# Order of the opening loads and two row buffers for h1 in a transformer layer on eight cores

## The edit

Chunks of W_k are all issued by SP directly after the first two tiles of x. The transposes of tiles 0 and 1 and the loads of b1 follow them, where before b1 came first and the transposes stood between the third and the fifth chunk. POOL waits for the sixth W_k chunk to land before it issues its first load; W_q is then one transfer instead of two halves around W_v. h1 gets two row buffers, taken in turn by all tiles, so that `h1(t)` waits for the transpose of tile t-2 instead of t-1. The room comes from kf, the turned k, which has one buffer instead of two; ACT waits for the scores of the tile before. The loads of gamma and beta wait for the last of the Q products, one product later than before.

```diff
-    wqa = at("wqa", O_WQA, [8, 512], BF16)
-    wqb = at("wqb", O_WQB, [8, 512], BF16)
+    wq = at("wq", O_WQA, [8, 1024], BF16)
...
-    h1t = at("h1t", O_H1T, [1024], BF16)
+    h1t = [at("h1t0", O_H1T, [1024], BF16), at("h1t1", O_KF + 2048, [1024], BF16)]
...
-    kf = at("kf", O_KF, [2, 8, 128], BF16)
+    kf = at("kf", O_KF, [8, 128], BF16)
...
         def q_half(i):
...
-            if i < 1:
-                PE.wait_ge(s_qld[i + 1], 16)
+            if i < 0:
+                PE.wait_ge(s_qld, 16)
...
         def h1(t):
             A.wait_ge(s_r1, t + 1)
             if t >= 2:
-                A.wait_ge(s_h1tp[(t - 1) % 2], 16 * ((t - 1) // 2 + 1))
-            A.activation(out=h1t1[:] if t == 1 else h1t[:], in_=slot(t), func=AF.Identity,
+                A.wait_ge(s_h1tp[t % 2], 16 * (t // 2))
+            A.activation(out=h1t[t % 2][:], in_=slot(t), func=AF.Identity,
...
         def kf_out(t, g):
             A.wait_ge(s_ktr, 2 * t + g + 1)
-            A.copy(out=kf[:, t % 2, 4 * g:4 * g + 4, :],
+            if t >= 1:
+                A.wait_ge(s_sc, 2 * t)
+            A.copy(out=kf[:, 4 * g:4 * g + 4, :],
...
         for t in range(2):
             SP.dma_start(out=xs[:, t], in_=rows(x_h, t)).then_inc(s_xld[t], 16)
+        for kk in range(8):
+            SP.dma_start(out=kst[:, kk],
+                         in_=wqkv_h[kk * 128:(kk + 1) * 128, 1024:2048]).then_inc(s_kld[kk], 16)
+        for t in range(2):
+            h1_tp(t)
         SP.wait_ge(s_cst, 1)
         for g in range(4):
             SP.dma_start(out=b1w[32 * g:32 * g + 1].rearrange("p (c n) -> p c n", c=2),
...
-        for kk in range(8):
-            if kk in (3, 4):
-                t = kk - 3
-                SP.wait_ge(s_h1, t + 1)
-                SP.dma_start_transpose(out=h1f[:, 0, :, t, :], in_=(h1t, h1t1)[t][:]
-                                       ).then_inc(s_h1tp[t], 16)
-            SP.dma_start(out=kst[:, kk],
-                         in_=wqkv_h[kk * 128:(kk + 1) * 128, 1024:2048]).then_inc(s_kld[kk], 16)
...
-        GP.dma_start(out=wqa, in_=wsrc[:, :, 0:512]).then_inc(s_qld[0], 16)
+        GP.wait_ge(s_kld[5], 16)
+        GP.dma_start(out=wq, in_=wsrc[:, :, 0:1024]).then_inc(s_qld, 16)
         GP.dma_start(out=wv, in_=wsrc[:, :, 2048:3072]).then_inc(s_vld, 16)
-        GP.dma_start(out=wqb, in_=wsrc[:, :, 512:1024]).then_inc(s_qld[1], 16)
         for kk in range(8):
             GP.dma_start(out=wost[:, kk], in_=wo_h[kk * 128:(kk + 1) * 128, :]
                          ).then_inc(s_old[kk], 16)
...
-        GP.wait_ge(s_Q, 2 * (T - 1))
+        GP.wait_ge(s_Q, 2 * T)
```

More of the change, by code:

```diff
@@ L118, in build @@
     b1lo = at("b1lo", O_SBD, [1024], BF16)
-    h1t1 = at("h1t1", O_V, [1024], BF16)
     gsb = at("gsb", O_WK, [4096], F32)
@@ L208, in build @@
     s_old = [sem(f"wo_loaded{i}") for i in range(8)]
-    s_qld, s_vld = [sem("wqa_loaded"), sem("wqb_loaded")], sem("wv_loaded")
+    s_qld, s_vld = sem("wq_loaded"), sem("wv_loaded")
     s_kc, s_oc = sem("wk_centred"), sem("wo_centred")
@@ L323, in q_half @@
             n = nQ(i)
-            p, wt = (i + 1) // 2, (wqb if i % 2 == 0 else wqa)
+            p, m0 = (i + 1) // 2, 4 * (1 - i % 2)
             hf = h1f[:, p % 2].rearrange("p k a n -> p k (a n)")
-            if i < 1:
-                PE.wait_ge(s_qld[i + 1], 16)
+            if i < 0:
+                PE.wait_ge(s_qld, 16)
             for r in range(2):
@@ L335, in q_half @@
                         mi = PE.matmul(pair(n)[:, m * 256:(m + 1) * 256],
-                                       lhsT=wt[:, kk, m * 128:(m + 1) * 128], rhs=hf[:, kk, :],
+                                       lhsT=wq[:, kk, (m0 + m) * 128:(m0 + m + 1) * 128], rhs=hf[:, kk, :],
                                        start=(kk == 0), stop=(kk == 7), skip_group_check=True)
@@ L346, in scores @@
                 mi = PE.matmul(pair(n)[:, a:a + 128],
-                               lhsT=kf[par * 64:par * 64 + 64, t % 2, j, :],
+                               lhsT=kf[par * 64:par * 64 + 64, j, :],
                                rhs=q_of(t, j)[par * 64:par * 64 + 64],
@@ L979, in h1_tp @@
                 SP.wait_ge(s_V, 4 * (t // 2) - 4)
-            SP.dma_start_transpose(out=h1f[:, (t // 2) % 2, :, t % 2, :], in_=h1t[:]
+            SP.dma_start_transpose(out=h1f[:, (t // 2) % 2, :, t % 2, :], in_=h1t[t % 2][:]
                                    ).then_inc(s_h1tp[t % 2], 16)
```

## The computation

```python
def _linear_attn(x, W_qkv, W_o):      # 16 heads of 64, chunks of 64 rows
    q, k, v = split(x @ W_qkv)
    k = _layernorm_noaffine(k)        # for each head
    # scan over chunks with a 64x64 state S for each head:
    #   y = S q + tril(q k^T) v ;  S = S + v^T k
    return y @ W_o
def ffn(x):                           # 1024 -> 4096 -> 1024
    h = layernorm(x) * gamma + beta
    h = gelu(qlinear(h, w1, b1))      # weights ternary by their mean |w|,
    return qlinear(h, w2, b2)         # rows rounded to 8-bit integers
x = x + _layernorm(_linear_attn(_layernorm(x), W_qkv, W_o))
x = x + _layernorm(ffn(_layernorm(x)))
```

## The kernel as it stood

| | |
|---|---|
| time, median of 3 runs | 1606.2 us (1605.7 to 1608.01) |
| the profiled execution's own time | 1602.83 us |
| its span, slowest core (2) | 1601.3 us (cores 1591.7 to 1601.3) |
| granted TensorE clock, cores | 0.982 to 0.986 |
| PE busy | 1459.8 us, 91% |
| DVE, ACT, POOL busy | 1116.3, 662.8, 282.3 us |
| PE busy, 0 to 60 us | 3.87 us |
| PE busy, 60 to 100 us | 31.52 of 40 us |
| PE busy, 100 to 200 us | 77.11 of 100 us |
| PE busy, 200 to 600 us | 92.14 to 96.92 of each 100 us |
| PE busy, 800 to 1600 us | 791.75 of 800 us |
| DMA, 0 to 60 us | 235 GB/s |

### Profiler output for the unedited kernel

The page is one execution under the profiler, slowest core; times in us unless marked ns, Lnnn a source line. Parts: engine busy times, 40 slices in busy tenths (PEclk is TensorE's granted clock), DMA queues, the critical chain, the costliest instruction groups (busy, mean ns, idle before and its releaser), DMA issues.

```text
span 1601.3 us, 26580 instructions; the slowest of 8 cores (1591.7 to 1601.3 us)
## 1 busy us (share of the span) xinstructions
PE 1459.8 (91%) x8948; PEld 723.0 (45%) x8948; DVE 1116.3 (70%) x1861; ACT 662.8 (41%) x1057; POOL 282.3 (18%) x211
## 2 busy tenths in 40 slices
PE   0488599999999998689999999999999999999997
PEld 0245355655555555334444444444444444444443
DVE  3755356677777876676777767777677776767764
ACT  1078477677555655333323232232322323223231
POOL 1111124555667775000000000000000000000000
PEclk9989899999999999999999999999999999999999
DMA  9968868988889786243342543424334243342422
GB/s 192 294 162 250 195 160 203 215 228 230 188 188 214 197 180 159 90 89 79 81 100 61 107 74 81 100 61 111 71 82 98 60 111 71 89 92 60 103 52 66
DMA packets 285045, 209.94 MB, mean 131 GB/s; under 512 B 246632, under 2 KB 248680, under 8 KB 284912
## 3 DMA queue, kind: packets, MB, share of 16 engines
q1 hardware_dynamic: 261776, 131.16, 36.7%
q0 software_dynamic: 23136, 77.08, 18.1%
HBM read 119.03 MB, written 33.55 MB: 95 GB/s over the span
## 4 chain that ended last, share of the span: by engine, by line
PE 66%; DMA 12%; issue 7%; ACT 4%; DVE 4%; DVEq 3%; POOL 2%; SPq 2%; ACTq 1%; POOLq 0%
PE pz L439 28%; PE pp L427 27%; DMA pc<-w 7%; PE pp L317 4%; DMA h1f<-h1t 3%; PE pp L335 2%; PE pp L403 2%; POOL lt L1102 2%; DMA kst<-w_qkv 1%; PE pp L418 1%; ACT pc L887 1%; SPq L1007 1%; DVEq L725 1%; DVEq L512 1%; DVE wqtp L569 1%
## 5 line engine op out<-in xcount | busy, mean ns | idle before, releaser
L427 PE MATMUL pp<-w1p,xq1f 128*128 128x512 fp8e4 x2048 | 457.0, 381 | 0.0
L439 PE MATMUL pz<-w2p,xq2f 128*128 128x512 fp8e4 x2048 | 447.1, 379 | 0.0
L439 PEld LDWEIGHTS pz<-w2p,xq2f 128*128 128x128 bf16 x2048 | 200.4, 98 | 241.6
L427 PEld LDWEIGHTS pp<-w1p,xq1f 128*128 128x128 bf16 x2048 | 195.8, 98 | 243.9 <-issue 19.9
L638 DVE TENSOR_REDUCE st<-gsb 128x1 f32<-128x1024 f32 x128 | 152.6, 1214 | 130.6 <-ACT gsb L895 130.4
L901 ACT ACT_TABLE_LOAD x31 | 39.8, 1283 | 469.5 <-DVE st L677 469.5
L1102 POOL TENSOR_SCALAR lt<-pc,st 128x1024 bf16<-128x1024 f32 x64 | 192.5, 3008 | 143.6 <-DMA pc<-w 83.2
L895 ACT ACTIVATE gsb<-pp,st 128x1024 f32<-128x1024 f32 x128 | 142.1, 1110 | 104.5 <-PE pp L427 98.7
L317 PE MATMUL pp<-wk,h1f 128*128 128x512 bf16 x512 | 121.2, 389 | 68.9 <-DMA h1f<-h1t 33.2
L317 PE MATMUL pp<-wv,h1f 128*128 128x512 bf16 x512 | 125.8, 390 | 15.7 <-ACT kt L838 12.6
L1123 POOL DMA_DIRECT2D pc<-w x128 | 82.8, 647 | 215.7 <-ACT pc L887 115.0
(11 more groups left out here) (114 smaller groups left out, 1511.5 us busy)
## 6 DMA issues: line engine op xcount, KB each, us to landing
pc<-w POOLq DMA_DIRECT2D x128, 512.0 KB, 5.9
xs<-x SPq DMA_DIRECT2D x32, 512.0 KB, 5.7
x1s<-xs SPq DMA_DIRECT2D x32, 512.0 KB, 4.6
xs<-x1s SPq DMA_DIRECT2D x32, 512.0 KB, 3.6
out<-xs SPq DMA_DIRECT2D x32, 512.0 KB, 3.1
wost<-w_o POOLq DMA_DIRECT2D x8, 512.0 KB, 49.3
kst<-w_qkv SPq DMA_DIRECT2D x8, 512.0 KB, 19.5
wv<-w_qkv POOLq DMA_DIRECT2D x1, 2048.0 KB, 31.6
```

Of the source, the lines that this page charges most:

```text
L427: mi = PE.matmul(half(n, h), lhsT=xf[:, kk, :], rhs=w1q[:, kk % 4, c0:c0 + 512, kk // 4], start=False, stop=(kk == 7), skip_group_check=True)
L439: mi = PE.matmul(PZ[:, h * 512:(h + 1) * 512], lhsT=xq2f[:, t % 2, kk, :], rhs=w2q[:, kk % 16, h * 512:(h + 1) * 512, kk // 16], start=(kk ...
```

## Measured

The edit saved 0.65% of the run time.

The changed kernel took 1595.93 us (median of 4 runs, 1593.89 to 1600.33) against 1607.11 us of the kernel before in the same comparison (4 runs, 1605.7 to 1608.06): a ratio of 0.9935 with a 95% interval of 0.991 to 0.996. It lies inside the forecast range, 5 us above the forecast of 1591 us. These ratios need not equal the quotient of the two medians shown beside them.

A forecast was written before the change was run, and what follows sets the result against it. It took VectorE's preparation, fed by DMA, to bound the start and PE the FFN half. 1606.2 less 11, 5 and 1 us gave about 1589; with some lost to weight-piece loads it said 1591 us, between 1580 and 1603.

The forecast's parts named there:

- W_k's late landing: Opening: the last W_k chunk lands only at 57 us, because W_k shares the DMA engines with everything on POOL's (GpSimd's) queue.
- VectorE's preparation bounds the start, and shifts with the loads: Opening: with W_k first, its centring ends by about 35 us, W_o's runs 50 to 68 us, tile 0 about 11 us earlier.
- the timing of W_o: Opening: W_o, now last, lands until about 62 us; centring follows the landings unless b1, landing near 48 us, holds it.
- The second row buffer for h1 saves 5 us at tiles 6 and 7, and 1 us elsewhere: Attention half: second transpose is issued during the first, saving 5 of ACT's 11.3 us wait, plus 1 us for shorter waits.
- The further 1 us: Attention half: the few shorter waits for the single row buffer elsewhere, counted as 1 us saved.
- The single buffer for the turned k costs nothing: Attention half: one kf buffer costs nothing, since PE turns a tile's k after the scores of the tile before.
- The FFN half only shifts: FFN half: bound by PE, so it only shifts in time.
- the loads of gamma and beta wait one product longer: Loads of gamma and beta: their later gate is passed while POOL still works on its last pieces.
- the first term: Opening: tile 0 starts about 11 us earlier on VectorE, counted as 11 us off the time.
- the other two: Attention half, row buffers: 5 us of ACT's 11.3 us wait and 1 us for the few shorter waits.
- The 2 us held back for weight pieces that don't start earlier: Whole kernel: some gain is lost to loads of weight pieces that don't start earlier, so 1591 instead of about 1589 us.
- The rival: Opening: late transposes and b1 crawl under POOL's 12 MB, starts stay late, pieces crowd first tiles: 1611 us; slower 0.10.

## Looking back

### Why the prediction was right in the time and half right in its reasons

The main cause of the gain is the order of the opening loads. With it alone, and the buffers of the kernel before, the mean span of a core fell by 6.5 us (1593.1 to 1586.7 us), as it did with the whole change timed again (6.4 us); with the row buffers alone it did not fall (1593.6 us, ratio 0.9997, 0.9979 to 1.0015). What it does is let VectorE take W_o's row mean out from 55.4 instead of 62.3 us on, and so begin tile 0 6.8 us earlier. Which part of the new order earns this, W_k ahead of b1 and the transposes on SyncE's queue, GpSimd's wait for the sixth W_k chunk, or W_q as one transfer, was not tried apart. The forecast put W_k's late landing down to the traffic of GpSimd's queue alone; in the kernel before, SyncE also issued its last four chunks only between 21.8 and 34.8 us, behind two transposes.

- **VectorE's preparation bounds the start, and shifts with the loads: right in kind, too large in size.** The forecast had W_o's centring (taking its row mean out) run from 50 to 68 us and tile 0 begin 11 us earlier. Its centring began at 55.4 us (means of 8 cores; before 62.3) and tile 0 at 73.1 us (before 79.9): 6.8 us. The step that failed is the timing of W_o. The forecast let its chunks land until 62 us with centring close behind, and thought that the load of the bias b1, which VectorE splits before W_o, would be the gate at about 48 us. VectorE was through with b1 at 35.7 us in the changed kernel, and then idle for 20.6 us until the first W_o chunk, issued behind W_q and W_v at 21.1 us, landed 35 us later. From that landing the 17.5 us of centring run back to back, so it is the first chunk's landing, not the last's, that counts: the last one even landed later than before (67.2 against 65.7 us). With W_o issued before W_v the centring started at 41.5 us and tile 0's V still came only 2 us earlier, since W_v then landed at 67.6 us. Either way the start waits for the last of GpSimd's opening loads, which are now issued only from 19 us on.
- **The second row buffer for h1 saves 5 us at tiles 6 and 7, and 1 us elsewhere: wrong.** ScalarE's wait of 9 to 13 us did vanish, but tile 8's rows came at the same distance or later: from tile 6's rows to tile 8's it took 54.4 us with two buffers, and with one 51.3 us in the kernel before and 50.4 us with the new order of loads. The forecast counted 5 of the 11.3 us because the second transpose shares queue and engines with the first; it priced a wait instead of what held up what it waited for. Both transposes were held by a burst of weight pieces, and on the slowest cores the second one, issued at 165.6 us instead of 180.2 us, landed at 192 us as before: it waited on SyncE (its issue took 10.1 us instead of 1.25) and then for the DMA engines. With these loads spaced out (each of eight pieces waits until an older one has been summed) it took 37.4 us, and then the number of row buffers made no difference (ratios 0.9923 and 0.9928). The further 1 us, for shorter waits elsewhere, has no run of its own; the mean span shows nothing of it (6.5 us less without the row buffers, 6.4 us with them).
- **The single buffer for the turned k costs nothing: consistent.** The row buffers and the single kf together left the time as it was; they weren't tried apart, so a small gain of the one could hide a small cost of the other. The traces leave little room for it: ScalarE's idle time before its copies of the turned k was 4.7 us before and 5.7 us with both changed (16.1 and 14.6 us in the new order of loads, with and without them), means of 8 cores, and no score product, for which it now waits, ended any of it.
- **The FFN half only shifts: right.** From its first product with w2 to the end the mean core took 892.3 us before and 892.2 us after. That the loads of gamma and beta wait one product longer cost nothing that can be seen there.
- **The sum.** 17 us were counted and 1591 us forecast; the kernel took 1595.93 us against 1607.11 us. The step that holds is worth 6.8 us, and the mean core gained 6.4 us in the repeat; the first term was 4 us too large and the other two, 6 us, should have been 0. That the time still fell in the range, 5 us from the forecast, is in part luck: the slowest core gained 11.2 us in that comparison, more than the mean core did in the repeats. The 2 us held back for weight pieces that don't start earlier have no run of their own; the first piece landed at 68.5 us against 67.2 before (means of 8 cores). The rival, in which late transposes and b1 hold back everything for 1611 us, didn't happen: the first transpose had landed by 23.5 us, when PE's first K product started (33.2 us before).

The Trainium skill says, in "DMA: Bandwidth & Descriptors", section "Queues, rings and completion order", that each DMA engine goes round the queues it has work for, a packet at a time. The traces agree in kind, though none shows the single packets: the transposes of tiles 6 and 7 on SyncE's queue took 15.7 to 26.6 us to land on the eight cores of the changed kernel, beside GpSimd's burst of pieces, and 3.5 to 7.3 us with the burst spaced out, though the two queues are separate.

### What to carry to other kernels

A wait for a buffer is worth what the transfer behind it would otherwise do: look at whether the transfer is slow on its own before adding a buffer, and if something crowds it, space that out instead. When opening loads are put in order, list for each the work that follows its landing and the time that this takes; the first landing of a long serial piece of work (here W_o's, with 17.5 us behind it) can count for more than the last byte. And where the slowest of several cores is the metric, compare the spans of all of them too: a gain of 6.4 us that the slowest core's scatter hid in the repeat (ratio 0.9975, 0.9941 to 1.0009) was plain in their mean.

### What was unexpected of the hardware

- Stalls choose their cores. With the burst of pieces spaced out, three of eight cores passed tiles 6 to 10 without a stall in the profiled execution, and the others met one a pair of tiles later; the spans of the eight identical programs ran from 1564.4 to 1590.2 us. Why a core meets it or not stays open.
- Issuing a transpose can block its engine. After the opening it took 1.2 to 3.2 us, mostly 1.25 us, where the one before had landed; 3.1 to 7.1 us in the opening of the changed kernel; and 4.5 to 11.0 us for tile 7's, behind tile 6's that had not landed. Elsewhere some behind an unfinished one took 1.2 us too, so that alone doesn't do it. What stands behind it in SyncE's program waits as well; the store of x1 went out at 175.8 us in the changed kernel.
- PE's 32 Q products for tiles 0 and 1 took 5.95 us at 40.9 us in the changed kernel, and 3.66 us at 63.3 us in the kernel before. The granted clock was 0.74 from 40 to 60 us after the change, and 1.00 from 60 to 80 us before it: products that start early between long waits run partly at the lower of the two clocks (1.2 instead of 2.4 GHz). It cost nothing here, as the start waited for W_o. With W_o issued before W_v it did stand in the way: the two V products behind W_v's landing took 3.57 and 2.60 us, where in the kernel before they took 1.89 us each. The windows of core 3 of the changed kernel and then of core 2 of the kernel before:

```profile
40.00:60.00 20.00, 11.27 (x50) 6.35 (x51) 3.48 (x6) 1.76 (x3) 0.00 (x0) 0.74 1.06 214
```

```profile
60.00:80.00 20.00, 17.78 (x113) 10.87 (x112) 18.50 (x27) 3.98 (x6) 4.27 (x8) 1.00 0.87 270
```
